# Two LSTM layers on one core: one wait per instruction in the step that makes h

## The edit

The wait for o's sigmoid (`o_a`, `o_b`) is taken out of VectorE's step, and with it the counting up on ScalarE and the two semaphores; ScalarE finishes in order, and the tanh of c, whose wait stays, comes after that sigmoid. In the first half `whole_h` moves ahead of `high_h`, as it already was in the second half. `hi_a` and `hi_b` are counted up once in a step, by `high_h`, and the wait ahead of `low_h` uses the step's count `now`, which the other waits use.

```diff
-  "gates_a tr_a to_a pre_a preo_a g_a o_a pr_a c_a tc_a hi_a h_a "
-  "gates_b tr_b to_b pre_b preo_b g_b o_b pr_b c_b tc_b hi_b h_b xadd "
+  "gates_a tr_a to_a pre_a preo_a g_a pr_a c_a tc_a hi_a h_a "
+  "gates_b tr_b to_b pre_b preo_b g_b pr_b c_b tc_b hi_b h_b xadd "
...
-  nc.scalar.activation(first.sig_o[:], first.pre_o, ACT.Sigmoid, scale=scale).then_inc(s["o_a"], 1)
+  nc.scalar.activation(first.sig_o[:], first.pre_o, ACT.Sigmoid, scale=scale)
...
-  nc.scalar.activation(second.sig_o[:], second.pre_o, ACT.Sigmoid, scale=scale).then_inc(s["o_b"], 1)
+  nc.scalar.activation(second.sig_o[:], second.pre_o, ACT.Sigmoid, scale=scale)
...
   transposed(second, v, second.o).then_inc(s["to_b"], 1)
-  dve.wait_ge(s["o_a"], now)
   dve.wait_ge(s["tc_a"], now)
+  whole_h(first, v, u)
   high_h(first, u).then_inc(s["hi_a"], 1)
-  whole_h(first, v, u).then_inc(s["hi_a"], 1)
   dve.wait_ge(s["g_b"], now)
   multiply(second).then_inc(s["pr_b"], 1)
   dve.wait_ge(s["to_b"], now)
   both_parts(second.pre_o, u, second.o).then_inc(s["preo_b"], 1)
-  dve.wait_ge(s["hi_a"], dve.snap(r * (2 * U) + (2 * (v * V + u) + 2)))
+  dve.wait_ge(s["hi_a"], now)
   low_h(first, v, u).then_inc(s["h_a"], 1)
   dve.wait_ge(s["pr_b"], now)
   new_c(second).then_inc(s["c_b"], 1)
-  dve.wait_ge(s["o_b"], now)
   dve.wait_ge(s["tc_b"], now)
-  whole_h(second, v, u).then_inc(s["hi_b"], 1)
+  whole_h(second, v, u)
   high_h(second, u).then_inc(s["hi_b"], 1)
-  dve.wait_ge(s["hi_b"], dve.snap(r * (2 * U) + (2 * (v * V + u) + 2)))
+  dve.wait_ge(s["hi_b"], now)
   low_h(second, v, u).then_inc(s["h_b"], 1)
```

## The program it belongs to

```python
def step(carry, xw_t):                 # 1024 steps, batch 4, hidden 512
    prev_h, prev_c = carry
    a = xw_t + prev_h @ Wh             # Wh is 512 x 2048
    i = sigmoid(a[:, :512]); f = sigmoid(a[:, 512:1024])
    o = sigmoid(a[:, 1024:1536]); g = tanh(a[:, 1536:])
    next_c = f * prev_c + i * g
    next_h = o * tanh(next_c)
    return (next_h, next_c), next_h
...
x = x + lstm(x, cond_1024, Wx, Wh, b)
```

## Baseline

| | us |
|---|---|
| median of three runs | 8198.32 (8195.32 to 8200.61) |
| the profiled execution | 8200.22 |
| its span, first to last instruction | 8197.8 |
| TensorE busy | 5499.8 (67% of the span) |
| VectorE busy | 5649.4 (69%) |
| ScalarE busy | 2290.9 (28%) |
| GpSimd busy | 845.8 (10%) |

### Profiler output for the unedited kernel

The page is one execution under the profiler, slowest core; times in us unless marked ns, Lnnn a source line. Parts: engine busy times, 40 slices in busy tenths (PEclk is TensorE's granted clock), DMA queues, the critical chain, the costliest instruction groups (busy, mean ns, idle before and its releaser), DMA issues. The chain is left out here.

```text
span 8197.8 us, 410594 instructions
## 1 busy us (share of the span) xinstructions
PE 5499.8 (67%) x169280; PEld 4151.5 (51%) x169280; DVE 5649.4 (69%) x37427; ACT 2290.9 (28%) x12741; POOL 845.8 (10%) x2143
## 2 busy tenths in 40 slices
PE   0666666666666666666883666666666666666666
PEld 0455555555555555555431555555555555555555
DVE  7666666666666666666677666666666666666666
ACT  5322222222222222222354222222222222222222
POOL 5100000000000000000012000000000000000000
PEclk5999999999999999999996999999999999999999
DMA  2000000000000000000001000000000000000001
GB/s 82 16 0 0 0 0 0 0 0 0 0 0 0 0 0 0 0 0 0 0 0 42 0 0 0 0 0 0 0 0 0 0 0 0 0 0 0 0 0 41
DMA packets 32261, 37.24 MB, mean 5 GB/s; under 512 B 6112, under 2 KB 22496, under 8 KB 32224
## 3 DMA queue, kind: packets, MB, share of 16 engines
q1 hardware_dynamic: 32224, 36.76, 1.3%
HBM read 28.34 MB, written 8.39 MB: 4 GB/s over the span
## 5 line engine op out<-in xcount | busy, mean ns | idle before, releaser
L404 PE MATMUL q_PA<-scratch,q_H 128*8 128x256 f16 (+1 forms) x32768 | 1260.9, 274 | 1148.3 <-DVE q_H L619 1148.3
L404 PE MATMUL p_PA<-scratch,p_H 128*8 128x256 f16 (+1 forms) x32768 | 1260.6, 274 | 1145.4 <-DVE p_H L619 1145.3
L404 PEld LDWEIGHTS q_PA<-scratch,q_H 128*8 128x8 f16 (+1 forms) x32768 | 647.1, 90 | 1640.1 <-DVE q_H L619 1613.1
L404 PEld LDWEIGHTS p_PA<-scratch,p_H 128*8 128x8 f16 (+1 forms) x32768 | 647.1, 90 | 1637.6 <-DVE p_H L619 1610.8
L404 PE MATMUL q_PB<-scratch,q_H 128*8 128x256 f16 (+1 forms) x32768 | 1249.7, 273 | 0.0
L404 PE MATMUL p_PB<-scratch,p_H 128*8 128x256 f16 (+1 forms) x32768 | 1249.6, 273 | 0.0
L593 DVE STREAM_TRANSPOSE q_GT<-q_PA 128x192 f32<-128x192 f32 (+1 forms) x2048 | 526.3, 295 | 743.8 <-PE q_PA L404 743.8
L593 DVE STREAM_TRANSPOSE p_GT<-p_PA 128x192 f32<-128x192 f32 (+1 forms) x2048 | 526.3, 295 | 743.3 <-PE p_PA L404 743.3
L404 PEld LDWEIGHTS q_PB<-scratch,q_H 128*8 128x8 f16 (+1 forms) x32768 | 833.8, 92 | 60.8
L404 PEld LDWEIGHTS p_PB<-scratch,p_H 128*8 128x8 f16 (+1 forms) x32768 | 833.9, 92 | 60.4
L492 ACT ACTIVATE q_GBA<-q_PREA 128x24 f32<-128x24 f32 x1024 | 196.0, 191 | 1968.9 <-DVE q_PREA L598 1968.9
(11 more groups left out here) (220 smaller groups left out, 9761.2 us busy)
## 6 DMA issues: line engine op xcount, KB each, us to landing
scratch<-in_x_dram SPq DMA_DIRECT2D x8, 1024.0 KB, 5.3
out_dram<-xa SPq DMA_DIRECT2D x16, 512.0 KB, 5.9
xb<-in_L_cond_Wx_dram SPq DMA_DIRECT2D x8, 384.0 KB, 6.5
xb<-in_L_cond_Wh_dram SPq DMA_DIRECT2D x8, 384.0 KB, 6.3
xa<-in_L_cond_Wx_dram SPq DMA_DIRECT2D x8, 384.0 KB, 6.0
xa<-in_L_cond_Wh_dram SPq DMA_DIRECT2D x8, 384.0 KB, 5.9
xb<-in_L_cond_Wx_dram SPq DMA_DIRECT2D x8, 128.0 KB, 6.8
xb<-in_L_cond_Wh_dram SPq DMA_DIRECT2D x8, 128.0 KB, 6.6
```

The lines of the kernel that those rows point to most:

```text
L404: last = nc.tensor.matmul(half.banks[buf][Q * j:Q * j + rows, 0:GA * Q], H[:, u, k, 0:rows], w16[:, part, k, j, half_cols(half)], start=False,
```

## Forecast, written ahead of the run

The prediction took a circle of dependent work, 3.602 us a step over 2048 steps, to bound the kernel. Two shorter wakings, 0.067 + 0.067 = 0.134 us a step, give 274 us off: 7924 us, range 7895 to 7990.

## Measured

Change in run time: -3.4%.

The changed kernel takes **7918.5 us** (median of four runs, 7913.5 to 7920.4) against 8198.4 us: 279.8 us less, a ratio of 0.9658 (95% interval 0.9641 to 0.9675). The forecast was 7924 us with a range of 7895 to 7990. The profiled execution's span is 7911.4 us.

What follows compares the result with a forecast made beforehand.

Steps and rivals of the forecast that it cites:

- The bound: Both LSTM loops: each step is a circle of dependent work, 3.602 us a step, 90% of the span.
- The waking of 0.10 us: VectorE after the tanh of c: 0.10 us where the later wait stands alone, about 0.035 where it goes with an instruction.
- First half, 0.067 a step: VectorE's first-half `whole_h`: without the wait for o, waking falls from 0.10 to about 0.035 us; 0.067 taken, bounds 0 to 0.07.
- Second half, 0.067 of TensorE's 0.068: Second half's h comes 0.067 us sooner, so TensorE's stand of 0.068 goes nearly whole; then TensorE's own issue is late next.
- Order, count and count-ups at nothing: First-half order, VectorE's register operation (under line 598) and ScalarE's count-ups: worth nothing, the order give or take 0.007 us a step.
- Sum: Both halves: 0.067 + 0.067 = 0.134 us a step, times 2048 = 274 us, giving 7924 us.
- One waking alone: Rival 1: only one half's waking pays, the other's gain is lost; 8061 or 8059 us, chance 0.11.
- the change does nothing (8198): Rival 2: the tanh wait keeps its 0.10 us, or VectorE needs that after any stand; 8198 us, chance 0.05.
- the clock falls: Rival 3: TensorE, busier at 72%, gets a lower granted clock in the loop; 8360 us at 0.85, chance 0.02.
- the rule of the Trainium skill: Rule against the forecast: a semaphore after each copy costs nothing extra; by it the sum would be 0, 8198 us.

Runs made afterwards that it cites:

- the exchanged waits: Kernel before with the waits for o's sigmoid and the tanh of c exchanged in both halves, both kept: 7911.8 us against 8192.0, ratio 0.9659.
- the third place: Changed kernel with a long-met wait added at the first half's multiply: 8054.2 us with it ahead of the wait for `g_a`, 7915.6 us with it after.
- 16 matmuls between: Changed kernel with 16 instead of 12 of the second half's matmuls ahead of the wait for the second half's h: 8108.6 us, ratio 0.9891.
- the other edits alone: Changed kernel with both waits for o's sigmoid and their count-ups back, keeping single count and new order: 8186.5 us against 8192.0, ratio 0.9993.

## Review

### Why the prediction was right

- *The bound.* A circle of waits, 3.602 us a step. Shown: 0.138 us out of the step gave 280 us, with the same counted instructions and clock. The 3.58 us added up from one step are a common step; the mean of 3.602 has the longer eighth step in it.
- *The waking of 0.10 us, and what makes it.* Shown by the exchanged waits and by the third place: it needs two waits, with the one met last alone on the sequencer. The prediction had read this from the rows; what it had not seen is that the gain does not need the wait to go, as the exchange has it with the wait kept.
- *First half, 0.067 a step.* It gave 0.072 alone (with what the other edits may give). The waking went from 0.102 to 0.032 us, the lower end of the rows, where 0.035 was taken. The end of the o transpose was named as what would stop it from falling further; the first loop's trace shows no such hold. `whole_h` starts 5 to 9 ns before that end, and the second half, which has no transpose just ahead, wakes in 0.032 us too.
- *Second half, 0.067 of TensorE's 0.068.* It gave 0.067 alone. TensorE's issue is late next, as said: 16 matmuls between cost their whole time. The parts were read a little off: 28 matmuls take 0.7695 us, not 0.762, so TensorE's stand was 0.0605 of the 0.830, and another 0.005 comes from the group behind it, whose 16 matmuls start over 0.343 us after a stand and over 0.338 without one (traces of the first loop).
- *Order, count and count-ups at nothing.* The count-ups and the order were each taken back alone, the single count was tried only together with the order, and none moved the time by more than the interval. The register operation does not run under line 598, as the prediction has it: its record starts at 2003.35, under line 611 and just ahead of line 601. That it costs nothing held all the same: `whole_h` or `high_h`, whichever is first, to `low_h` takes 0.315 us with it and 0.316 without (the other edits alone).
- *Sum.* 0.134 us a step forecast, 0.138 measured by the step; 274 us against 280. By the traces of the first loop the 0.138 are 0.070 of waking in the first half, 0.0605 between TensorE's groups, 0.005 in the second group and 0.002 spread over the rest. So the first half was forecast 0.003 too low and the second some 0.002 too high. The mechanism and its size were right; that two readings from rows of 0.01 us came within 6 us over 2048 steps is in part luck.
- *Rivals.* One waking alone does pay about half, but nothing held the other back: the weight load of the second group has no idle time ahead of it. That the change does nothing (8198) and that the clock falls (1.00 in the loop after) are out; TensorE's busy share did not rise to 72% either but to 2473.24 / 3545 = 70%, as its busy time fell with the stand. On the rule of the Trainium skill, "VectorE: DVE Perf Modes", section "The DRAIN you can't avoid": for counting up the runs agree with it (7915.2 us with, 7918.5 without); it does not carry over to waits, where 138.6 us lie between two orders of the same two waits.

What stays open: whether the 5 us of the other edits alone are real, and why a wait that stands alone takes 0.07 us more; the runs show the price and the order of the records, not the reason.

### What to carry to other kernels

Where an instruction needs two waits and both must stay, put the one that is met last where it goes with the instruction (in these kernels that is the one written first), and let the one that has long been met stand alone; look for EVENT_SEMAPHORE records of the sequencer just ahead of an engine's start on the path. In a chain of short steps such a waking on the chain is worth its 0.07 us times the number of steps, and the idle time ahead of a group divided by its count shows it. After each such gain, look for what is late next before trying the same again.

### What the runs showed of the hardware that was not expected

The two waits cost 0.07 us or nothing by their order in the program, with the same instructions, 2048 EVENT_SEMAPHORE records of 21 ns and the same engines' work. And a VectorE sum of 128x24 took 0.26 instead of 0.17 us where it started 0.10 us after a GpSimd instruction of 0.32 us on 128x64, and it then ended 0.045 to 0.050 us after that one's end; where it started 0.21 us after it, it took 0.17. Where GpSimd started 0.2 us sooner, behind its addition at once, the first sum's mean fell from 175 to 171 ns and the step by 0.014 us.
